# Cosine attention: summing the second queries' weights over both key halves on GpSimd, and inverting the second half of the denominators one unit earlier

## The diff under test

The denominators no longer stream the weights of all 256 queries with the first keys and then those of the second 128 queries with the second keys. They stream the first 128 queries' weights, and then one sum of both key halves' weights for the second 128 queries. GpSimd makes these sums (add_halves) in a tile `both`, two operations for each half of the heads, each for four heads, behind the six units of the half. On GpSimd the split of the tokens moves between the two halves' sums. On VectorE the second half of the inversion is issued after the weighting of unit 4 (j = 4) instead of unit 5. The last sequence has its two variances of the next layer beside the sums.

```diff
@@ -260,6 +260,7 @@
             return ET3[:, 6 * half + 4 + odd, q * P:(q + 1) * P]
 
         den_step = sem("den_step")
+        both_done = sem("both_done")
         spread_ready = sem("spread_ready")
         ones3 = sb("ones3", [P, HG, 32])
 
@@ -378,6 +379,7 @@
         xn2, base4, yo = (piece4(2 * BLK).rearrange("p (r t d) -> p r t d", r=2, d=D) for _ in range(3))
         pieceW = carve(wqkvf)
         half_bias = pieceW(D)
+        both = wqkvf[:, 1024:].rearrange("p (h o n) -> p h o n", h=2, o=2)
         bstz = pieceW(TBK * 6).rearrange("p (t k) -> p t k", k=6)
         mvz = pieceW(TBK * 2).rearrange("p (t k) -> p t k", k=2)
         vepsz, rstdz, meanz, offsetz, minus = (pieceW(TBK) for _ in range(5))
@@ -1067,22 +1069,23 @@
                 if g == 0:
 
                     wait(pe, den_step, b.count(7, -6))
-                for what in range(2):
-                    for k in range(TPB):
-                        for r in range(HG):
-                            h = HG * g + r
-                            w = weights3(2 * g + r // 2, r % 2, k)
-                            if what == 0:
-                                rows = slice(DH1 * (r % 2), DH1 * (r % 2 + 1))
-                                last = nc.tensor.matmul(bank[4][rows, (r // 2) * S + k * P:(r // 2 + 1) * S],
-                                                        Vc[:, b.rem % 2, k, h, :], w, start=(k == 0 and r < 2),
-                                                        stop=(k == 1), skip_group_check=True)
-                            else:
-
-                                last = nc.tensor.matmul(bank[5][32 * r:32 * r + 32, k * P:S], ones3[:, g, :], w,
-                                                        start=(k == 0 and g == 0), stop=(k == 1 and g == HG - 1),
-                                                        skip_group_check=True)
-                    last.then_inc(num_ready, 1)
+                for k in range(TPB):
+                    for r in range(HG):
+                        rows = slice(DH1 * (r % 2), DH1 * (r % 2 + 1))
+                        last = nc.tensor.matmul(bank[4][rows, (r // 2) * S + k * P:(r // 2 + 1) * S],
+                                                Vc[:, b.rem % 2, k, HG * g + r, :], weights3(2 * g + r // 2, r % 2, k),
+                                                start=(k == 0 and r < 2), stop=(k == 1), skip_group_check=True)
+                last.then_inc(num_ready, 1)
+                for part in range(TPB):
+                    if part == 1:
+                        pe.wait_ge(both_done, b.count(4, g + 1))
+                    for r in range(HG):
+                        q = (2 * g + r // 2) % 4
+                        w = weights3(2 * g + r // 2, r % 2, 0)[:, 0:P] if part == 0 else both[:, g // 2, r % 2, q * P:(q + 1) * P]
+
+                        last = nc.tensor.matmul(bank[5][32 * r:32 * r + 32, part * P:(part + 1) * P], ones3[:, g, :], w,
+                                                start=(part == 0 and g == 0), stop=(g == HG - 1), skip_group_check=True)
+                last.then_inc(num_ready, 1)
 
             def spread3(b, v):
 
@@ -1604,8 +1607,8 @@
                         weight3(b, j)
                     if j == 0 and prev2.valid():
                         apply3(prev2)
-                    if j in (3, 5) and prev.valid():
-                        invert3(prev, j // 2 - 1)
+                    if j in (3, 4) and prev.valid():
+                        invert3(prev, j - 3)
                     if 6 <= j < 10 and prev.valid():
                         divide3(prev, j - 6)
                     if b.plus(2).valid():
@@ -2136,26 +2139,49 @@
                 x = X[:, at:at + TPB, :] if b.fixed() else X[:, bass.ds(at, TPB), :]
                 nc.gpsimd.tensor_copy(x, xn[:, 0:TPB, :]).then_inc(c_kept, 1)
 
-            def cosformer(b):
+            def add_halves(b, half):
+                pool.wait_ge(s3_taken, b.count(UNITS, 6 * half + 6))
+                nc.gpsimd.tensor_tensor(beat[:, 1 + half:2 + half], mhalf[:, 0:1], mhalf[:, 0:1], op=ALU.add)
+
+                wait(pool, num_ready, b.count(8, 4 * half - 4) if not b.fixed() or b.index() > 0 else 0)
+                for c in range(2):
+                    u, cols = 6 * half, slice(c * S, (c + 1) * S)
+                    nc.gpsimd.tensor_tensor(both[:, half, :, cols].rearrange("p o (q n) -> p o q n", n=P),
+                                            ET3[:, u + 2 * c:u + 2 * c + 2, :].rearrange("p o (q n) -> p o q n", n=S)[:, :, :, P:S],
+                                            ET3[:, u + 4:u + 6, cols].rearrange("p o (q n) -> p o q n", n=P),
+                                            op=ALU.add).then_inc(both_done, 1)
+
+            def cosformer(b, beside={}):
                 nxt2, prev = b.plus(2), b.plus(-1)
                 if nxt2.valid():
                     fetch_experts(nxt2)
-                    finish_sum(nxt2)
-
-                    wait(pool, p3_ready, nxt2.count(UNITS, -UNITS))
-                    pool.wait_ge(c_copied, nxt2.count(1, 1))
-                    nc.gpsimd.tensor_tensor(beat[:, 0:1], mhalf[:, 0:1], mhalf[:, 0:1], op=ALU.add)
-                    at = nxt2.count(S)
-                    x = XT[:, at:at + S] if nxt2.fixed() else XT[:, bass.ds(at, S)]
-                    hi, lo = xt3[:, nxt2.rem % 2, 0, :], xt3[:, nxt2.rem % 2, 1, :]
-                    nc.gpsimd.tensor_copy(hi, x).then_inc(xt3_done, 1)
-
-                    pool.wait_ge(xt3_done, nxt2.count(2, 1))
-                    nc.gpsimd.tensor_tensor(beat[:, 0:1], mhalf[:, 0:1], mhalf[:, 0:1], op=ALU.add)
-                    nc.gpsimd.tensor_tensor(lo, x, hi.bitcast(F32), op=ALU.subtract).then_inc(xt3_done, 1)
+                for half in range(2):
+                    if half in beside:
+                        beside[half]()
+                    if half == 1 and nxt2.valid():
+                        split_tokens(nxt2)
+                    if b.valid():
+                        add_halves(b, half)
+                if nxt2.valid():
                     keep_sum(nxt2)
                 if prev.valid():
                     deviations(ln3_step, prev.count(6, 6), rstd3_step, TPB, prev.count(2, 0))
+
+            def split_tokens(nxt2):
+                finish_sum(nxt2)
+
+                wait(pool, p3_ready, nxt2.count(UNITS, -UNITS))
+                pool.wait_ge(c_copied, nxt2.count(1, 1))
+                nc.gpsimd.tensor_tensor(beat[:, 0:1], mhalf[:, 0:1], mhalf[:, 0:1], op=ALU.add)
+                at = nxt2.count(S)
+                x = XT[:, at:at + S] if nxt2.fixed() else XT[:, bass.ds(at, S)]
+                hi, lo = xt3[:, nxt2.rem % 2, 0, :], xt3[:, nxt2.rem % 2, 1, :]
+                nc.gpsimd.tensor_copy(hi, x).then_inc(xt3_done, 1)
+
+                pool.wait_ge(xt3_done, nxt2.count(2, 1))
+                nc.gpsimd.tensor_tensor(beat[:, 0:1], mhalf[:, 0:1], mhalf[:, 0:1], op=ALU.add)
+                nc.gpsimd.tensor_tensor(lo, x, hi.bitcast(F32), op=ALU.subtract).then_inc(xt3_done, 1)
+
             cosformer(Batch(-1, 2))
             cosformer(Batch(-1, 3))
             over_sequences(pool, 0, cosformer, end=B - 1)
@@ -2189,9 +2215,7 @@
             last_b = Batch(0, B - 1).plus(0)
             nc.gpsimd.memset(minus, -1.0).then_inc(bias_step, 1)
             nc.gpsimd.tensor_tensor(half_bias, fb2[:, :], mhalf[:, 0:1].to_broadcast([P, D]), op=ALU.mult).then_inc(bias_step, 1)
-            deviation_pre(0)
-            deviation_pre(1)
-            cosformer(last_b)
+            cosformer(last_b, {0: lambda: deviation_pre(0), 1: lambda: deviation_pre(1)})
             pool.wait_ge(bias_step, 2)
             twice(0)
             deviation_pre(2)
```

## The computation

```python
Q = (x @ Wq + bq).reshape(Bsz, Tlen, H, dh)        # 16, 256, 16, 64
K = (x @ Wk + bk).reshape(Bsz, Tlen, H, dh)
V = (x @ Wv + bv).reshape(Bsz, Tlen, H, dh)
Qp, Kp = jax.nn.relu(Q), jax.nn.relu(K)
angles = math.pi / (2.0 * Tlen) * jnp.arange(Tlen)
# a scan over tokens, with kc, ks_ = Kp * cos, Kp * sin, and the same of Qp
S_cos = S_cos + kc[..., :, None] * v[..., None, :]
S_sin = S_sin + ks_[..., :, None] * v[..., None, :]
z_cos, z_sin = z_cos + kc, z_sin + ks_
num = einsum('bhi,bhij->bhj', qc, S_cos) + einsum('bhi,bhij->bhj', qs, S_sin)
den = jnp.maximum(jnp.sum(qc * z_cos + qs * z_sin, axis=-1), 1e-06)[..., None]
out = num / den                                     # then out @ Wo + bo
```

## Where the time went without the edit

| | |
|---|---|
| median of 3 runs | 1162.72 us (1157.67 to 1163.87) |
| profiled execution, its own time | 1159.59 us |
| its span | 1157.8 us |
| TensorE busy | 1063.0 us, 92% |
| VectorE busy | 703.2 us, 61% |
| ScalarE busy | 432.6 us, 37% |
| GpSimd busy | 438.3 us, 38% |
| TensorE's share of the chain that ended last | 81% |
| of it L1054 scores, L1077 numerators, L1082 denominators | 9%, 8%, 4% |

### Its profile

How to read it: one execution, slowest core, us unless ns; L and a number is a source line. 1 busy time by engine, 2 the same in 40 slices (tenths; PEclk the granted TensorE clock), 3 DMA queues, 4 the chain that set the end, 5 groups by cost and what they waited for, 6 DMA issues and landing times.

```text
span 1157.8 us, 26839 instructions
## 1 busy us (share of the span) xinstructions
PE 1063.0 (92%) x9568; PEld 794.1 (69%) x9568; DVE 703.2 (61%) x1726; ACT 432.6 (37%) x919; POOL 438.3 (38%) x705
## 2 busy tenths in 40 slices
PE   2789999988799999999899999999999999998996
PEld 1355555545588888888766777767777777775775
DVE  2778888872374444444355666656666676657753
ACT  1256666665431332232443332312322232320364
POOL 4266676744362344532422222222222122201364
PEclk7799999997698999999899999999999999999998
DMA  4545555533301121112200000000000000000001
GB/s 104 105 112 120 117 110 120 118 92 87 96 1 53 51 54 53 51 53 45 96 13 10 10 10 11 11 12 10 8 7 10 10 11 10 10 2 1 1 29 46
DMA packets 60019, 54.20 MB, mean 47 GB/s; under 512 B 8495, under 2 KB 51887, under 8 KB 59895
## 3 DMA queue, kind: packets, MB, share of 16 engines
q1 hardware_dynamic: 45034, 36.85, 13.4%
q0 software_dynamic: 4320, 8.86, 3.1%
q10 hardware_dynamic: 10544, 6.84, 2.1%
HBM read 36.96 MB, written 15.56 MB: 45 GB/s over the span
## 4 chain that ended last, share of the span: by engine, by line
PE 81%; DMA 5%; DVE 4%; ACT 3%; issue 3%; POOL 3%; SPq 1%; ACTq 0%; DVEq 0%; POOLq 0%
PE bank L1032 10%; PE bank L1054 9%; PE bank L1077 8%; PE bank L968 6%; PE bank L1104 5%; PE bank L1039 5%; PE bank L1082 4%; PE bank L945 4%; PE bank L910 3%; PE bank L955 3%; PE bank L734 3%; PE bank L1151 2%; PE bank L895 2%; PE bank L1161 2%; PE bank L943 2%
## 5 line engine op out<-in xcount | busy, mean ns | idle before, releaser
L1538 DVE TENSOR_TENSOR ET<-bank,dtab 128x512 f32<-128x512 f32 x192 | 128.3, 684 | 94.4 <-PE bank L1054 93.9
L1233 DVE TENSOR_REDUCE nm<-bank 128x2 f32<-128x512 f32 (+1 forms) x192 | 122.8, 684 | 47.0 <-PE bank L693 45.3
L1749 ACT ACTIVATE ET<-bank 128x512 f32<-128x512 f32 x192 | 110.1, 596 | 76.0 <-PE bank L714 69.4
L1032 PE MATMUL bank<-xt,wqkv 128*128 128x256 f32 x768 | 123.7, 304 | 11.5 <-POOL xt L2155 5.2
L1032 PEld LDWEIGHTS bank<-xt,wqkv 128*128 128x128 f32 x768 | 102.2, 197 | 36.2 <-issue 19.1
L1989 POOL TENSOR_SCALAR_AFFINE_SELECT ET<-ET 128x256 f32<-128x256 f32 (+1 forms) x192 | 90.8, 483 | 79.1 <-ACT ET L1749 76.9
L1885 ACT ACTIVATE arenaB<-bank 128x512 f32<-128x512 f32 x62 | 37.1, 598 | 223.5 <-PE bank L1082 164.0
L1054 PE MATMUL bank<-arenaA 64*128 64x128 f32 (+1 forms) x1024 | 112.2, 349 | 5.7 <-DVE ET L1538 5.7
L2092 POOL DMA_INDIRECT spare<-x,idx x71 | 67.4, 949 | 114.5 <-PE bank L933 93.5
L1077 PE MATMUL bank<-ET,arenaC 128*64 128x256 f32 (+1 forms) x1024 | 98.6, 335 | 0.0
L1896 ACT ACTIVATE arenaA<-bank,bq 128x256 f32<-128x256 f32 x128 | 60.9, 476 | 98.0 <-PE bank L1032 98.0
(11 more groups left out here) (222 smaller groups left out, 2114.8 us busy)
## 6 DMA issues: line engine op xcount, KB each, us to landing
scr<-arenaC SPq DMA_DIRECT2D x16, 384.0 KB, 3.0
arenaA<-scr SPq DMA_DIRECT2D x32, 192.0 KB
y<-spare SPq DMA_DIRECT2D x71, 64.0 KB
arenaA<-scr SPq DMA_DIRECT2D x32, 128.0 KB
w<-in_w ACTq DMA_DIRECT2D x16, 256.0 KB, 3.2
arenaC<-in_xT SPq DMA_DIRECT2D x16, 128.0 KB, 2.9
arenaA<-scr SPq DMA_DIRECT2D x32, 64.0 KB
X<-in_x ACTq DMA_DIRECT2D x16, 128.0 KB, 4.1
```

Of the source, the lines that this page charges most:

```text
L1032: last = nc.tensor.matmul(ps[:, k * S:(k + 1) * S], wqkv[v][:, k, j * P:(j + 1) * P], x[:, u, :], start=(n == 0), stop=(n == 2))
L1233: nc.vector.tensor_reduce(out, bank[max_bank(b, i // 2) + i % 2][:, :].rearrange("p (h k) -> p h k", k=keys), axis=AX.X, op=ALU.max, negat ...
L1538: nc.vector.tensor_tensor(ET3[:, j, :].rearrange("p (h q) -> p h q", h=shape[1]), bank[2 + j % 2][:, :].rearrange("p (h q) -> p h q", h=sh ...
L1749: nc.scalar.activation(ET[:, 3 * g + u, :], bank[i % 2][:, :], ACT.Exp, scale=DK0 ** -0.5).then_inc(exp_done, 1)
```

## Expected

TensorE was taken as the bound in the cosine attention, its matmuls one behind the other. 1162.7 us - 12.8 (shorter denominators) + 20 (moved inversion), sums at nothing, gave 1170 us, range 1160 to 1184.

## On the chip

Run time went up by 1.3%.

The changed kernel takes 1176.96 us (median of 4 runs, 1172.71 to 1178.0) against 1163.3 us of the kernel before in the same comparison: a ratio of 1.013, 95% interval 1.0101 to 1.0158.

The account below looks back on a forecast made before the run.

Parts of the forecast that it names:

- the move: Inversion's second half ahead of unit 5's weighting on VectorE: fourth scores 1.3 to 1.4 us late, 15 sequences, +20 us.
- GpSimd's sums: Four sums of 128x512 per sequence on idle GpSimd, about 1.5 us each, ready before their denominators: cost nothing.
- the saving: A third fewer columns streamed by TensorE's denominators: 0.2 us per group, four groups in 16 sequences, -12.8 us.
- The worse case that was named: Score groups behind shorter gaps also slow, as 1.83 instead of 1.06 us behind 2.05 us: up to 1.8 us more per sequence.
- nothing behind the late scores gives the stall back: All that follows the fourth scores on TensorE is in order and gapless, so their 1.3 to 1.4 us delay stays.
- The rival that was named: A ScalarE wait of the projections brings TensorE to the fourth scores over a microsecond later, hiding the stall: 1150 us.
- The chances: For the whole changed kernel: faster 0.12, same 0.26, slower 0.62.

## Afterwards

### Why the forecast had the right sign and half the size

The main cause of the slowdown is the moved second half of the inversion. It puts about 1.5 us of VectorE work in front of the weighting of unit 5, which must be over before TensorE may overwrite the score banks, so that the fourth of the six groups of scores of each sequence starts about 1.3 us late. With the move alone the kernel before went from 1159.5 us (median of 19 runs beside the experiments) to 1182.4 us. Second to it come GpSimd's sums, which TensorE never waits for, but which hold up VectorE operations beside them: with the sums cut from 512 columns to two each, the changed kernel went from 1177.0 to 1167.7 us. The forecast had the move and the saving right and put the sums at nothing.

- The saving was forecast as 0.2 us for each of 64 groups of denominators, 12.8 us. It was right: a group went from 0.79 to 0.57 us in the chain, and with the move undone and the sums cut to two columns the kernel took 1146.4 us, 13.1 us below the kernel before.
- The move was forecast at 1.3 to 1.4 us for each of 15 sequences, 20 us, read from the slack of 0.3 us ahead of the fourth scores. It was right in the steady part of the layer: with the move alone TensorE's wait is 1.36 us on average. As a whole the move alone cost 22.9 us, more than 15 such waits; the last sequence lost 4.5 us (below).
- Of GpSimd's sums the forecast said: "It is idle there, and each sum is ready before its denominators come, so they cost nothing". This step failed. Both halves of the reason hold: before the change GpSimd sat idle for 9.95 us where a sequence's first two sums now fall, and TensorE nowhere in the layer waits for a sum. The conclusion doesn't, since the sums do not only take GpSimd's time. Beside them VectorE's operations with two inputs in SBUF last two to four times as long: the additions of the experts' outputs went from 0.35 to 1.40 us each (2.1 us per sequence), and the residual's addition of the bias from 0.42 to 0.87 us. Of this 0.56 us reached TensorE in the sequence of 706 to 738 us, as a wait of the fifth group of scores. With the sums cut to two columns, and the move kept, a steady sequence took 31.17 us instead of 31.80, and the kernel 9.3 us less. The measured time lay 7 us above the forecast 1170 us. Of what lifted it, 9.3 us are the sums and 1.3 us the move (21.3 us beside the shorter denominators, 20 forecast). Against them stand 0.3 us more of saving and a start 3.2 us lower: 1159.5 us, where the forecast started from a median of three runs, 1162.7 us. Counted from 1159.5 us the whole change costs 17.5 us.
- The worse case that was named, slower scores behind the new gaps, did not come in the steady part. Behind a gap of 1.27 us a score group took 1.13 us, as long as one without a gap, and the granted clock was 1.00, which is 2.4 GHz. In the last sequence, where no projections fill TensorE, the wait for unit 5 grew from 3.41 to 4.92 us, and the score group behind it took 2.08 us at a granted clock of 0.50, 1.2 GHz, where it had taken 1.36 us. But the clock fell there before the change as well (0.65 over the 4.9 us behind that wait), and with the shorter denominators alone a group behind a wait of 3.40 us also took 2.08 us, so how much of it the longer wait brought is not shown. That sequence, from output projection to output projection, went from 27.80 to 31.36 us, with a granted clock of 0.94 and 0.84; with the move alone it took 32.28 us. The 3.6 us compare with 1.2 us in a steady one, and the forecast had counted it like the others.
- Two of the 15 intervals between output projections hold a gap of about 2 us in which TensorE waits for nothing that the profile shows; the slow group of 1.83 us, from which the worse case was read, stands behind one of them. These two did not get longer: the first took 34.42 us before and 33.82 us after. In the trace before the granted clock was 0.71 over the 5.9 us behind its gap of 2.05 us; in the trace after it was 1.00 over the 5 us behind a gap of 1.79 us. So the 1.2 us of a steady sequence can't be multiplied by 15: from the first output projection to the last the layer went from 454.57 to 468.99 us, 14.4 us more.
- That nothing behind the late scores gives the stall back, since TensorE's work there is "in order and gapless", was right in the steady part: alone, the move lengthened a sequence by 1.42 us, about as much as the wait of 1.36 us. The rival that was named, a wait on ScalarE that hides the stall, showed nowhere.
- The chances don't fit the forecast time: 1170 us is 0.6% above the kernel before, yet slower had 0.62. By a mark of 2% the measured 1.3% counts as the same, which had 0.26.

Sizes per steady sequence, each part added to those named before it: shorter denominators -0.86 us, the move +1.44 us, the sums +0.63 us, together +1.21 us (30.59 to 31.80). The forecast had -0.8, +1.3 and 0.

The two costs are not independent. With the move undone and the sums in full the sums fall on the second half of the inversion, and the spreading of the reciprocals waits 0.94 us for it in each sequence; the kernel then took 1164.5 us. So the sums cost 1.32 us per sequence with the inversion behind unit 5 (29.73 to 31.05) and 0.63 us with it in front. The move does spare the inversion the collision, but it pays 1.44 us for what saves 0.69. Each way the sums give back most or more than all of the 0.86 us that the shorter denominators save.

Here are the rows of the granted clock in the changed kernel, behind the first wait of a steady sequence, behind the one of the last, and over the whole of the last (stretch: us, busy time of PE, PEld, DVE, ACT, POOL, then PEclk, DMA share, GB/s):

```profile
724.30:730.30 6.00, 5.42 (x53) 3.78 (x53) 5.82 (x14) 1.44 (x3) 3.16 (x5) 1.00 0.00 1
...
1078.50:1084.00 5.50, 5.48 (x26) 3.76 (x28) 3.24 (x13) 0.00 (x0) 3.06 (x5) 0.50 0.00 0
...
1058.58:1089.94 31.36, 23.96 (x233) 17.36 (x231) 20.73 (x60) 2.39 (x4) 9.02 (x14) 0.84 0.00 1
```

and the last one over the same sequence in the kernel before:

```profile
1045.35:1073.15 27.80, 22.09 (x234) 15.86 (x232) 20.72 (x60) 2.39 (x4) 3.72 (x8) 0.94 0.00 1
```

### What to carry to other kernels

Work given to an idle GpSimd is not free because it ends in time: look in the timeline at what VectorE runs beside it, and count each VectorE operation there that reads two operands from SBUF (or casts from SBUF to SBUF, as here from f32 to fp32r) as lasting until about the GpSimd operation's end. Before an operation is moved ahead on an in-order engine, read the slack of what then stands behind it; here 0.3 us of slack met 1.5 us of work. And where two parts come in one change, take each away by itself: the saving of 13 us was there all along, under two costs. No run here shows a way to have it: the kernel of 1146.4 us leaves half of the denominators uncomputed, and with the sums in full both places of the inversion were slower than the kernel before.

### What the hardware showed that was not expected

Which VectorE operations GpSimd's sums held up can be read from their durations beside a sum and without one:

| VectorE operation | inputs | without a sum | beside one |
|---|---|---|---|
| experts' addition, scalar_tensor_tensor 128x128 | two in SBUF | 0.35 us | 1.40 us |
| last step of the inversion, scalar_tensor_tensor 128x128 | two in SBUF | 0.35 us | 1.27 us |
| bias addition, tensor_tensor 128x256 | two in SBUF | 0.42 us | 0.87 us (a sum beside two thirds of it) |
| cast of the reciprocals, 128x128 | one in SBUF | 0.23 us | 0.68 us |
| reciprocal 128x128 | one in SBUF | 0.95 us | 0.94 us (a sum beside two thirds of it) |
| residual, tensor_tensor 128x256 | PSUM and SBUF | 0.42 us | 0.42 us |

The held ones are not all slower by one factor (it lies between 2 and 4); they end shortly after a sum ends, 0.1 to 0.3 us behind it. Two experts' additions, for instance, take 2.73 us beside two sums of 2.57 us, and the bias addition, begun at 710.44 us while a sum ran until 710.99, ended at 711.28. The trace has the first experts' addition start 0.01 us ahead of the first sum (724.51 and 724.52 us), and yet the addition was the one held; so small a difference does not show which was first. The sums themselves take 1.27 to 1.29 us, whether they meet the inversion or the additions. GpSimd can be held up too: its copy of 128x256 behind the sums went from 0.39 to 0.59 us where it met the bias addition (710.94 to 711.53 us).

The Trainium skill, page "SBUF — State Buffer", section "Who interferes with whom", says that VectorE and GpSimd share one pair of SBUF ports, which one instruction takes whole for its duration, so that the other "fully blocks"; and that a VectorE instruction with two inputs in SBUF is one of those that need it while GpSimd reads SBUF, as are copies and casts in a two-port mode. The durations of the table agree with it, those that were not held up as well: the reciprocal has one SBUF input, and the residual has its other one in PSUM. Whether the cast ran in such a mode, no run shows.
